# Cross-attention's batches as one sequence over the groups, and last-key weights stored by head group

**Profile.** How to read it: one execution, slowest core, us unless ns; L and a number is a source line. 1 busy time by engine, 2 the same in 40 slices (tenths; PEclk the granted TensorE clock), 3 DMA queues, 4 the chain that set the end, 5 groups by cost and what they waited for, 6 DMA issues and landing times. The chain is left out here.

```text
span 1135.0 us, 15725 instructions
## 1 busy us (share of the span) xinstructions
PE 1025.6 (90%) x5747; PEld 859.0 (76%) x5748; DVE 602.9 (53%) x1022; ACT 387.8 (34%) x734; POOL 335.0 (30%) x256
## 2 busy tenths in 40 slices
PE   7999999986699969999999987667999999999995
PEld 7988888875468857878787876656888888888884
DVE  2647787885543334473736466441266545557361
ACT  2346666664232121120202111331255425344240
POOL 0238685842010000000000000342254552556261
PEclk9999999999799988999999999568999999999999
DMA  9413433323742131101011001932156653666200
GB/s 331 127 38 84 108 92 107 99 69 105 280 162 87 37 121 47 39 27 37 22 47 38 1 1 31 390 120 107 40 180 209 204 193 117 207 224 233 84 23 15
DMA packets 76148, 127.23 MB, mean 112 GB/s; under 512 B 12375, under 2 KB 25399, under 8 KB 75072
## 3 DMA queue, kind: packets, MB, share of 16 engines
q1 hardware_dynamic: 70176, 111.84, 29.7%
q0 software_dynamic: 4880, 12.59, 3.4%
q10 hardware_dynamic: 1040, 2.10, 0.5%
HBM read 112.03 MB, written 17.89 MB: 114 GB/s over the span
## 5 line engine op out<-in xcount | busy, mean ns | idle before, releaser
L64 PE MATMUL f_up<-f_w_hi,f_xT_lo 128*128 128x512 f32 x320 | 129.5, 405 | 1.4 <-DVE f_xT_lo L59 1.4
L66 PE MATMUL f_up<-f_w_hi,f_xT_hi 128*128 128x512 f32 x320 | 125.8, 393 | 0.0
L65 PE MATMUL f_up<-f_w_lo,f_xT_hi 128*128 128x512 f32 x320 | 125.6, 392 | 0.0
L1231 POOL TENSOR_TENSOR f_w_lo<-f_raw,f_w_hi 128x2048 fp32r<-128x2048 f32 x19 | 101.5, 5368 | 56.4 <-ACT f_w_hi L1329 56.4
L1329 ACT CAST f_w_hi<-f_raw 128x2048 fp32r<-128x2048 f32 x48 | 91.8, 1916 | 35.4 <-PE f_up L66 18.4
L1231 DVE TENSOR_TENSOR f_w_lo<-f_raw,f_w_hi 128x1024 fp32r<-128x1024 f32 (+1 forms) x57 | 99.8, 1781 | 3.1 <-issue 1.9
L954 POOL COPY s_v<-s_v_all 128x1024 f32<-128x1024 f32 x4 | 4.2, 1042 | 322.1 <-PE s_ring L66 322.1
L597 ACT ACTIVATE x_attn<-x_score,x_negmax 128x257 f32<-128x257 f32 x128 | 59.0, 475 | 49.5 <-DVE x_negmax L625 49.4
L59 DVE TENSOR_TENSOR f_hT_lo<-f_hT,f_hT_hi 128x512 fp32r<-128x512 f32 x40 | 27.6, 691 | 90.1 <-ACT f_hT_hi L1343 90.1
L1343 ACT CAST f_hT_hi<-f_hT 128x512 fp32r<-128x512 f32 x40 | 23.5, 587 | 140.5 <-PE f_hT L1577 140.5
L64 PEld LDWEIGHTS f_up<-f_w_hi,f_xT_lo 128*128 128x128 f32 x320 | 60.8, 190 | 13.2 <-DVE f_xT_lo L59 1.8
(11 more groups left out here) (281 smaller groups left out, 2533.2 us busy)
## 6 DMA issues: line engine op xcount, KB each, us to landing
f_raw<-in_w SPq DMA_DIRECT2D x32, 1024.0 KB, 5.0
f_raw<-in_ffn_wo SPq DMA_DIRECT2D x16, 1024.0 KB, 7.6
x_end_all<-last_key_weights SPq DMA_DIRECT2D x32, 256.0 KB, 3.4
o_raw<-ctx_out SPq DMA_DIRECT2D x8, 1024.0 KB, 4.8
ctx_out<-ctx_tile SPq DMA_DIRECT2D x22, 256.0 KB, 3.9
p_wq<-in_Wq SPq DMA_DIRECT2D x4, 1024.0 KB, 10.1
x_raw<-in_ctx SPq DMA_DIRECT2D x32, 128.0 KB, 3.2
o_wo<-in_Wo SPq DMA_DIRECT2D x4, 1024.0 KB, 10.0
```

What stands on the lines that cost most here:

```text
L64: nc.tensor.matmul(out, lhs_lo, rhs_hi, start=first, stop=False)
L65: nc.tensor.matmul(out, lhs_hi, rhs_lo, start=False, stop=False)
L66: return nc.tensor.matmul(out, lhs_hi, rhs_hi, start=False, stop=last)
L1231: return engine.tensor_tensor(w_lo[:, p, at], raw[:, p, at], w_hi[:, p, at].bitcast(F32), ALU.subtract)
```

**Old kernel.**

| | us |
|---|---|
| median of 3 runs | 1131.27 |
| range of the runs | 1125.94 to 1131.32 |
| profiled execution, its own time | 1136.73 |
| profiled span | 1135.0 |
| PE busy | 1025.6 (90%) |
| DVE busy | 602.9 (53%) |
| ACT busy | 387.8 (34%) |
| POOL busy | 335.0 (30%) |

**Computes.**

```python
q_r = jnp.einsum('bshq,hqr->bhsr', q_big, W_qr)
k_r = jnp.einsum('bld,hdr->bhlr', kv_rope, W_kr)
scores = jnp.einsum('bhsr,bhlr->bhsl', q_r, k_r)
attn = jax.nn.softmax(scores, axis=-1)
ctx_c = jnp.einsum('bhsl,bld->bhsd', attn, kv_rope)
```

**Modification.** The list of steps no longer ends each group with the "aT" and "av" of its last two batches: only the query products and the two late ranks stay between the groups, and the two batches' products come in the first two slots of the next group. The last group's two are at the end of the list. The last-key weights lie in DRAM as (head group, row) instead of (row, head group): the store writes with 4-byte pieces, the reload is contiguous as before, and the addition on VectorE reads all of its operands in order.

```diff
@@ steps of cross_attention
             for b in range(GB):
-                if b >= LAG:
-                    steps += probs(i, b - LAG)
+                n = GB * i + b
+                if n >= LAG:
+                    steps += probs(*divmod(n - LAG, GB))
                 steps += [("sc", i, b)]
                 if more and b < SLOTS:
                     steps += [("qr", i + 1, b)]
-                if b >= LAG:
-                    steps += [("av", i, b - LAG)]
+                if n >= LAG:
+                    steps += [("av", *divmod(n - LAG, GB))]
...
-            a, z = GB - LAG, GB - 1
             if more:
-                steps += probs(i, a) + queries(i + 1, 0) + [("qr", i + 1, PAIRS - 2), ("av", i, a)] + queries(i + 1, 1)
-                steps += [("qr", i + 1, PAIRS - 1)] + probs(i, z) + queries(i + 1, 2) + [("av", i, z)] + queries(i + 1, 3)
-            else:
-                steps += probs(i, a) + [("av", i, a)] + probs(i, z) + [("av", i, z)]
+                steps += queries(i + 1, 0) + [("qr", i + 1, PAIRS - 2)] + queries(i + 1, 1) + [("qr", i + 1, PAIRS - 1)]
+                steps += queries(i + 1, 2) + queries(i + 1, 3)
+        for b in range(GB - LAG, GB):
+            steps += probs(SG - 1, b) + [("av", SG - 1, b)]
@@ share_end, on SyncE
-                    sp.dma_start(sh.end_dram[n], end[:, u]).then_inc(end_out[u], 16)
+                    sp.dma_start(sh.end_dram[n].rearrange("g p -> p g"), end[:, u], allow_slow_non_contiguous=True).then_inc(end_out[u], 16)
...
-                    row = sh.end_dram[n].rearrange("p g -> (p g)").unsqueeze(0).to_broadcast([P, 4 * P])
+                    row = sh.end_dram[n].rearrange("g p -> (g p)").unsqueeze(0).to_broadcast([P, 4 * P])
@@ "av" on VectorE
-                        nc.vector.scalar_tensor_tensor(
-                            out[n % OUTS].rearrange("p (g h s) -> p g h s", g=4, h=4),
-                            end_all[:, n % BUFS].rearrange("p (h s g) -> p g h s", h=4, g=4), sh.lastT[:, n:n + 1],
-                            bank[:, :].rearrange("p (g h s) -> p g h s", g=4, h=4), ALU.mult, ALU.add).then_inc(free, 1)
+                        nc.vector.scalar_tensor_tensor(out[n % OUTS], end_all[:, n % BUFS], sh.lastT[:, n:n + 1], bank[:, :],
+                                                       ALU.mult, ALU.add).then_inc(free, 1)
@@ decoder_layer
-        sh.end_dram = nc.dram_tensor("last_key_weights", (B, P, 4), F32, kind="Internal").ap()
+        sh.end_dram = nc.dram_tensor("last_key_weights", (B, 4, P), F32, kind="Internal").ap()
```

More of the change, by code:

```diff
@@ L442, in queries @@
             return [("qp", i, jj, e) for jj in quads for e in range(2)]
-        def late_ranks(i):
-            return queries(i, 0) + [("qr", i, PAIRS - 2), ("qr", i, PAIRS - 1)] + queries(i, 1)
         def keys(i, k):
```

**Outcome.** The edit cost 14.9% of the run time.

The changed kernel took 1300.43 us (median of 4 runs, 1291.57 to 1304.82) against 1131.3 us before: a ratio of 1.149, 95% interval 1.141 to 1.157, so it is slower by some 169 us. The profiled span went from 1135.0 to 1296.7 us.

What follows compares the result with a forecast made beforehand. It took TensorE as nearly always fed in the first three groups and a SyncE queue loop as the last group's pace. Terms -3 us (earlier last group) and +5 us (slower stores) gave +2 us: 1133 us, range 1123 to 1148.

Steps and rivals of the forecast that it cites:

- a loop on SyncE's queue: Last group: reload, context store, last-key store and its landing set the pace, 5.76 us a batch.
- The price of the store: 4-byte pieces add 0.5 to 1.5 us per store, taken 0.8; about six last-group stores on the loop: 5 us more.
- the slack: First three groups: last-key transfers have room, 2.15 us from store to reload in slots more than 5 us apart.
- 2 us more a store: Slower case: at 2 us per store the SyncE loop binds the earlier groups as well, near 1150 us.
- The moved products: Group boundaries: 4.8 us off VectorE each; nothing counted before two groups; last loop starts 4 us earlier, 3 us gained.
- The shorter addition: VectorE's last-key addition falls from 1.12 towards 0.75 us, but shortens no path in the last group, where VectorE awaits the reload.

**Why the prediction was wrong.**

The main cause, shown by taking the two halves of the change apart: the last-key weights, stored in 512 adjacent 4-byte pieces instead of 128 of 16 bytes, take 8.20 us instead of 1.43 us to land (the first store, with no context store ahead of it), and the queue of SyncE waits for that landing once in each of the 32 batches. The new store layout alone, with the old order of the steps, took 1348.9 us; the new order alone took 1132.8 us, against 1134.2 us for the kernel before. The whole change took 1300.4 us.

- **What bounds the stage.** The prediction read a loop on SyncE's queue (reload, context store, last-key store, wait for the landing) as the pace of the last group, at 5.76 us a batch. The trace bears that out, and after the change the same loop is the pace of all four groups: 9.5 to 12.4 us a batch inside the groups, with VectorE idle 4.6 to 5.5 us before each of two additions in a row, waiting for the reload.
- **The price of the store: the step that failed.** The prediction worked from one idea, that some part of a landing grows with the number of pieces, and took 0.5 to 1.5 us more, 0.8 us in its sum, on six stores; no row stood behind that part. It read the landing as 2.15 us with nothing queued ahead, but a context store was issued 0.38 us before that one; the first store, without one, took 1.43 us. With the change the first store took 6.8 us more (8.20 - 1.43), and in the mean over all 32 batches store to reload rose from 3.13 to 10.14 us, by 7.0 us. For pieces that lie apart the idea holds in kind: 512 pieces of 4 bytes, 512 bytes apart, brought the reload 3.18 us after their issue, 1.75 us more than the store before, still above the estimate. What it left out is that small pieces side by side land much later than small pieces that lie apart, and that made the remaining 5.0 us; with 16 bytes from piece to piece the reload came after 3.34 us. With 256 adjacent pieces of 8 bytes it came after 3.18 us, and the kernel took 1184.3 us.
- **How far it spreads.** The prediction saw the slack: it said that at 2 us more a store the earlier groups would be bound as well, and put that near 1150 us, just outside its own range of 1123 to 1148 us. It was not the sum, because the price was sized too low. Where a second, unread store raised the mean from the first store to the reload by 1.3, 1.7 and 2.4 us, the kernel took 1147.0, 1157.0 and 1167.9 us, so by these runs 1150 us was somewhat low for 2 us. After the change, between the first reload and the last, SyncE's waits for this landing rose by 216 us, and some 66 us of waits for other engines went away; these two make 150 of the 158.7 us by which that stretch grew.
- **The moved products.** The forecast was 3 us off the end by an earlier start of the last group, and nothing at the other boundaries. In the trace with the moved products alone the last group, with the boundary before it, is 3.6 us shorter, but the first three groups together, up to the last reload of the third, are 2.8 us longer: the reloads across the two earlier boundaries stand 4.9 us further apart. The kernel as a whole shows no clear difference (ratio 0.999, 0.996 to 1.002). "Nothing" was wrong for those boundaries; that the work coming back in the next slots costs the time there is likely, but not shown. On top of the slow store the same move was worth 48 us (1348.9 against 1300.4 us).
- **The shorter addition.** It fell from a median of 1.14 us to 0.75 us, as forecast, and shortened nothing: VectorE waited for the reload in 29 of the 32 batches, 191.6 us in all.
- **TensorE's clock.** In the stretch from the first addition to the last the mean granted clock fell from 0.99 to 0.78 of 2.4 GHz, the lower level of 1.2 GHz being 0.50; TensorE idles up to 8.2 us at a time there, waiting for splits that stand behind the additions. It goes with the waits and does not set the pace: between its first reload and its last, SyncE waits for no engine after the change, only for the store's landing.

The records of the DMA engines show the 512 packets of the first store within 1.3 us of its issue and then 6.9 us with no packet, until the reload; before the change these were 1.1 and 0.3 us. The Trainium skill, page "DMA: Bandwidth & Descriptors", section "Anatomy of one DMA — SWDGE (gpsimd) path", says that the semaphore update can only go once the last byte is confirmed in the target memory, and that this delay can be surprisingly long where the target is HBM. This trace agrees for a store issued by SyncE: 6.9 of the 8.20 us lie between the last packet and the reload. The same page's section "Rules for kernel authors" says that a non-contiguous last dimension becomes one descriptor per element, and to rearrange so that it is contiguous; the trace agrees with exactly 384 packets more a batch.

What stays open: which unit of the memory path makes adjacent small writes land so late, and from what distance on they no longer do. With 16, 64 and 512 bytes from piece to piece the first store differs little (3.34, 3.25 and 3.18 us), but beside the other transfers the kernel took 1167.9, 1157.0 and 1147.0 us, one run each. No run here has 4-byte pieces less than 16 bytes apart that are not adjacent, and a wider distance also spreads the pieces over more of DRAM (8 KB instead of 2 KB at 16 bytes); the runs do not tell the two apart.

**What to carry to other kernels.**

Before a small store changes its layout, look for who waits for its landing: a store that is waited for in a serial loop costs its full completion each time, and its 2 KB say nothing of that. Price the completion and not the packets: keep the written runs as long as the source allows (here 2 KB in adjacent pieces of 16 bytes landed in 1.4 us, of 8 bytes in 3.2 us, of 4 bytes in 8.2 us), and pay for a permuted read on an engine that has time, here 0.39 us a batch on VectorE. Two ideas in one change should be timed apart: here the moved products made no clear difference by themselves (1132.8 against 1134.2 us), and the store's layout by itself cost more than the whole change (1348.9 against 1300.4 us).

**What the runs showed of the hardware.**

- A store of 2 KB from 128 partitions to DRAM, issued by SyncE, landed by the reload's issue after 1.43 us in 128 adjacent pieces of 16 bytes, 3.18 us in 256 of 8 bytes and 8.20 us in 512 of 4 bytes; 512 pieces of 4 bytes, 512 bytes apart, took 3.18 us, and 16 bytes apart 3.34 us.
- The slow store also delayed its neighbours: the median landing of the 256 KB context stores from the ctx_tile buffers rose from 3.9 to 6.9 us and that of the 256 KB reload from 3.4 to 4.5 us, with the same bytes. With the new layout alone they were 7.6 and 4.7 us, with the new order of steps alone 3.9 and 3.4 us.
- An addition of 128x512 on VectorE with one PSUM operand took 1142 ns where its operand in SBUF was read with a step of 16 bytes, and 748 ns where it was read in order.
